# Softmax of a narrow cross attention: the subtraction of the row maximum divided between GpSimd and VectorE

**Profiler page.** The page is one execution under the profiler, slowest core; times in us unless marked ns, Lnnn a source line. Parts: engine busy times, 40 slices in busy tenths (PEclk is TensorE's granted clock), DMA queues, the critical chain, the costliest instruction groups (busy, mean ns, idle before and its releaser), DMA issues.

```text
span 941.6 us, 14717 instructions
## 1 busy us (share of the span) xinstructions
PE 668.6 (71%) x4035; PEld 482.9 (51%) x4044; DVE 637.3 (68%) x1576; ACT 398.6 (42%) x644; POOL 348.5 (37%) x677
## 2 busy tenths in 40 slices
PE   4595682689998996469999999986023657665674
PEld 2484561366565654258877778775011333333343
DVE  5384688355556554736666566655888899999995
ACT  1341330132323222135455454442236797777773
POOL 4546345012211222358999999982000000000000
PEclk9799797699999998669999999986557788778887
DMA  9584443111121112700000000000000000000001
GB/s 328 180 297 166 139 154 108 47 52 46 50 66 50 43 55 70 270 1 1 1 0 0 0 0 0 0 1 1 1 1 0 1 23 11 22 11 22 22 23 45
DMA packets 31367, 54.40 MB, mean 58 GB/s; under 512 B 4877, under 2 KB 24222, under 8 KB 30176
## 3 DMA queue, kind: packets, MB, share of 16 engines
q1 hardware_dynamic: 25184, 39.81, 12.5%
q0 software_dynamic: 5568, 13.58, 4.2%
q10 hardware_dynamic: 576, 0.55, 0.2%
HBM read 39.90 MB, written 15.89 MB: 59 GB/s over the span
## 4 chain that ended last, share of the span: by engine, by line
DVE 29%; issue 21%; PE 16%; POOL 11%; ACT 9%; DMA 6%; SPq 4%; DVEq 2%; another core or an unknown queue 1%; ACTq 1%; POOLq 0%
POOL nS L535 9%; DMA x_after_ffn<-row,niU 2%; PE bank L1103 2%; PE quad L922 2%; DVE hh L1970 2%; DMA row<-rows_by_expert 2%; DVE nS L1684 2%; SPq L411 2%; DVE ctxs L1921 2%; DVE nM L1687 2%; PE bank L1282 2%; POOL x_after_ffn L509 2%; ACT xn L672 1%; SPq L412 1%
## 5 line engine op out<-in xcount | busy, mean ns | idle before, releaser
L535 POOL TENSOR_SCALAR nS<-nS,nM 128x64 f32<-128x64 f32 x512 | 219.0, 453 | 44.3 <-DVE nM L1687 44.3
L509 POOL DMA_INDIRECT x_after_ffn<-row,niU x40 | 39.3, 983 | 171.1 <-DVE row L1585 159.2
L1282 PE MATMUL bank<-dT,hqT 128*128 128x256 bf16 x256 | 53.1, 378 | 44.5 <-ACT hqT L820 44.4
L993 PE MATMUL bank<-W2s,hidT 128*128 x320 | 75.9, 385 | 12.3 <-ACT hidT L638 12.3
L634 ACT ACTIVATE hid<-hid 128x512 f32<-128x512 f32 x40 | 25.2, 631 | 126.1 <-DVE hid L1576 120.0
L695 ACT ACTIVATE nS<-nS 128x512 f32<-128x512 f32 x64 | 40.0, 630 | 82.7 <-POOL nS L535 81.0
L976 PE MATMUL quad<-W1s,xts 128*128 x160 | 74.1, 607 | 0.0
L993 PEld LDWEIGHTS bank<-W2s,hidT 128*128 128x128 f32 x320 | 59.1, 190 | 28.4 <-issue 21.7
L1699 DVE TENSOR_TENSOR fo<-bank,boS 128x256 f32<-128x256 f32 x32 | 13.6, 424 | 80.0 <-PE bank L1103 80.0
L1087 PE MATMUL bank<-nVB,nPT 128*128 128x34 f32 x512 | 65.3, 284 | 0.0
L1087 PEld LDWEIGHTS bank<-nVB,nPT 128*128 128x128 f32 x512 | 62.2, 198 | 4.1 <-issue 0.2
(11 more groups left out here) (319 smaller groups left out, 1525.8 us busy)
## 6 DMA issues: line engine op xcount, KB each, us to landing
row<-rows_by_expert SPq DMA_DIRECT2D x44, 134.0 KB, 2.1
W1s<-in_ctxO SPq DMA_DIRECT2D x4, 1024.0 KB, 7.7
ctxs<-in_ctxT SPq DMA_DIRECT2D x4, 1024.0 KB
W1s<-in_W SPq DMA_DIRECT2D x8, 512.0 KB
W2s<-in_W SPq DMA_DIRECT2D x8, 512.0 KB
X<-x_after_ffn SPq DMA_DIRECT2D x8, 512.0 KB, 7.9
out<-yo SPq DMA_DIRECT2D x16, 256.0 KB, 2.1
b1s<-in_b SPq DMA_DIRECT2D x1, 2048.0 KB
```

Of the source, the lines that this page charges most:

```text
L509: pool.indirect_dma_start(x2_d, bass.IndirectOffsetOnAxis(ap=niU[:, h, u:u + 1], axis=0), row[h][:, u, 0:D], None, bounds_check=NT - 1, oo ...
L535: ins = pool.tensor_scalar(nS[q][:, m, :], nS[q][:, m, :], nM[q][:, m:m + 1], None, ALU.subtract)
L993: ins = pe.matmul(bank[6 + u % 2][:, 0:D], hidT[:, u % 2, c, :], W2s[:, bass.ds(ex, 1), c, :].rearrange("p o s -> p (o s)"), start=c == 0, ...
L1282: ins = pe.matmul(bank[(1, 7)[u // 2]][:, (u % 2) * D:(u % 2 + 1) * D], hqT[:, u % 2, c, :], dT[:, c, :], start=c == 0, stop=c == FT - 1)
```

**Old kernel.**

- median of three executions: 948.26 us (940.62 to 948.47)
- the profiled execution: 943.39 us, span 941.6 us
- granted TensorE clock, mean: 0.858
- PE busy over the span: 668.6 us (71%)
- DVE busy over the span: 637.3 us (68%)
- ACT busy over the span: 398.6 us (42%)
- POOL busy over the span: 348.5 us (37%)
- `nS` subtractions on POOL, L535: 512, 219.0 us in all, 453 ns each, from 392.0 to 642.4 us
- idle time of ACT before L695 (exponentials): 82.7 us, 81.0 of it ended by POOL nS L535
- idle time of POOL before L535: 44.3 us, ended by DVE nM L1687

**Computes.**

```python
q, k, v = proj(query, Wq, bq), proj(key, Wk, bk), proj(value, Wv, bv)
scores = jnp.einsum('bhqd,bhkd->bhqk', q, k) * scale
scores = scores + mask * -1000000000.0
attn = jax.nn.softmax(scores, axis=-1)
ctx = jnp.einsum('bhqk,bhkd->bhqd', attn, v)
return jnp.einsum('bsd,ed->bse', ctx, Wo) + bo
```

**Modification.** Of the 16 heads of a query tile GpSimd subtracts the maximum for the first 8, in 8 operations as before. VectorE subtracts it for the other 8 in one operation on 128 x 512 elements, issued right behind its maximum and after waiting for it. ScalarE takes VectorE's half first and then GpSimd's, each behind a semaphore of its own.

```diff
--- before.py
+++ after.py
@@ -344,6 +344,7 @@
         s_cdone = sem("s_cdone")
         s_ctx, s_bnd, s_bndT, s_flag, s_vg, s_vn = [sem(n) for n in ("s_ctx", "s_bnd", "s_bndT", "s_flag", "s_vg", "s_vn")]
         n_cb, n_xn, n_ct, n_xt, n_kv, n_kb, n_q, n_qe = [sem(n) for n in ("n_cb", "n_xn", "n_ct", "n_xt", "n_kv", "n_kb", "n_q", "n_qe")]
+        n_subv = s_sub
         n_S, n_add, n_max, n_sub, n_exp, n_pT, n_pTe, n_pv = [sem(n) for n in ("n_S", "n_add", "n_max", "n_sub", "n_exp", "n_pT", "n_pTe", "n_pv")]
         n_cn, n_cT, n_cTe, n_wo, n_fin = [sem(n) for n in ("n_cn", "n_cT", "n_cTe", "n_wo", "n_fin")]
         s_wl, s_wmx, s_war, s_wq, s_wT, s_wTe = [sem(n) for n in ("s_wl", "s_wmx", "s_war", "s_wq", "s_wT", "s_wTe")]
@@ -531,10 +532,9 @@
 
                     pool.wait_ge(n_max, b * 2 + (q + 1))
                     pool.sem_inc(s_idle, 1)
-                    for m in range(NH):
+                    for m in range(HG):
                         ins = pool.tensor_scalar(nS[q][:, m, :], nS[q][:, m, :], nM[q][:, m:m + 1], None, ALU.subtract)
-                        if m % HG == HG - 1:
-                            ins.then_inc(n_sub, 1)
+                    ins.then_inc(n_sub, 1)
 
                 def batch(b, h, last=False):
                     subtract(b, 0)
@@ -689,8 +689,8 @@
                     act.copy(ctxoT[:].rearrange("p c q -> p (c q)"), bank[0][:, 0:DC * P]).then_inc(n_cTe, 1)
 
                 def exps(b, q):
-                    for k in range(2):
-                        act.wait_ge(n_sub, b * 4 + (2 * q + k + 1))
+                    for k in (1, 0):
+                        act.wait_ge((n_sub, n_subv)[k], b * 2 + (q + 1))
                         half = nS[q][:, HG * k:HG * k + HG, :]
                         ins = act.activation(half, half, ACT.Exp)
                     ins.then_inc(n_exp, 1)
@@ -1685,6 +1685,8 @@
                        maskS[:, q, S - KW:S].unsqueeze(1).unsqueeze(1).broadcast_to([P, 4, 4, KW]), ALU.add).then_inc(n_add, 1)
                     v.wait_ge(n_add, b * 2 + (q + 1))
                     red(nM[q][:], nS[q][:], AX.X, ALU.max).then_inc(n_max, 1)
+                    v.wait_ge(n_max, b * 2 + (q + 1))
+                    tt(nS[q][:, HG:NH, :], nS[q][:, HG:NH, :], bc(nM[q][:, HG:NH], KW), ALU.subtract).then_inc(n_subv, 1)
 
                 def divide(b, q):
                     v.wait_ge(n_pv, b * 2 + (q + 1))
```

**Outcome.** Slower: a run takes 0.77% more time than it did.

The changed kernel took 949.58 us (median of 42 executions, 944.23 to 959.84), the kernel before, run beside it, 942.46 us (median of 42, 936.08 to 952.64). The ratio is 1.0077, with a 95% interval of 1.0056 to 1.0097: slower, by about 7 us. The profiled executions, at 946.57 and 943.39 us, lie closer together than the medians.

A forecast was written before the change was run, and what follows sets the result against it. The loop of VectorE and TensorE was taken to bound the attention stage: +0.32 us a batch over about 13 batches, +4 us, plus perhaps 1 to 2 us at the ends, from 948.3 to about 953 us, range 944 to 961.

The forecast's parts named there:

- The terms of the sum: Attention stage: +0.32 us a batch over about 13 batches, +4 us; first and last batches perhaps 1 to 2 us more.
- GpSimd's lateness: Attention stage: GpSimd's sixteen subtractions delay a batch once, through ScalarE's queue; halving them saves at most 1.10 us a batch.
- both insertions: VectorE's 128x512 subtraction between maximum and divide in each half lengthens the VectorE and TensorE loop, 0.71 us each with wait.
- The form of the sum: Attention batch: two VectorE subtractions added, GpSimd's delay taken off, 2 x 0.71 - 1.10 = +0.32 us.
- The first and last batches: Attention stage's ends: GpSimd is waited for less, VectorE's chain sets the pace; perhaps 1 to 2 us more.
- The strongest way to the other side: Subtraction fits into TensorE's busy time: batch towards 13.8 us, kernel about 934 us; faster by over 1% given 0.08.

**Why the prediction was right.**

It held in direction and range: 953 us was forecast from a base of 948.3 us, 949.58 us came against 942.46 us. The forecast difference was about +5 us, the measured one about +7 us (ratio 1.0077, interval 1.0056 to 1.0097). That the two times themselves lie only 3.4 us apart is in part luck: the base was 5.8 us above the 942.46 us measured beside the changed kernel, and the difference was forecast some 2 us too small. The terms of the sum, +4.2 us and 1 to 2 us, come to 953.5 to 954.5 us and not quite to 953.

**The main cause.** A half of a batch is the work on one query tile, from one row add of VectorE to the next. VectorE's subtraction of 0.69 us stands between its maximum and its divide, and TensorE's transposes, the projection and the next row add follow that divide. With this operation put in alone, GpSimd still doing all 16 heads, the kernel took 949.21 us, a ratio of 1.0094 (1.0064 to 1.0123), and a batch 15.1 to 15.2 us, against 14.87 us before and 15.14 us with the whole change. With the operation moved behind the divide the kernel took 935.28 us, a ratio of 0.9866 (0.9758 to 0.9973), and a batch 13.96 us.

**That GpSimd's lateness cost little.** It was said that GpSimd's sixteen operations, the busiest work of the stage, delayed a batch only once, by 1.10 us. With VectorE's subtraction left out and GpSimd's halved, a batch took 13.96 us, 0.91 us less. The step was right and its size 0.2 us too large: the half that GpSimd had delayed was taken to come down to about the 6.84 us of the other, and it stopped at 7.13 us, because TensorE's projection waits there, by 0.26 us, for ScalarE, which has the queries to write first. With TensorE busy 14.5 to 14.8 of 15 us in that kernel there was hardly more to win in any case.

**That both insertions lie in the loop of VectorE and TensorE.** VectorE's subtraction is put in once in each half, and both were said to lengthen the loop of row add, statistics, mask, maximum, divide, transposes and projection. This was right. The operation took 0.69 us as estimated. From the kernel without it to the changed one the halves grew from 7.13 and 6.83 to 7.57 us each, by 1.18 us together and not by 2 x 0.71 = 1.42, since the first of them had 0.3 us in which TensorE waited for ScalarE. That wait was overlooked in both terms, so that the two errors, 0.91 for 1.10 and 1.18 for 1.42, nearly cancel: +0.27 us a batch against the forecast +0.32. With 4 heads instead of 8 on VectorE, 0.42 us, the halves were 7.31 us, so the length of the operation is what counts and not its being there.

**The form of the sum.** The batch was forecast as 14.86 - 1.10 + 2 x 0.71 us, a gain and two costs added. But the parts of this change don't add: a batch is the longer of two chains. One is the loop of VectorE and TensorE, 13.96 us without the new operation and 15.14 us with it. The other, 14.87 us, goes from VectorE's maximum through GpSimd, ScalarE and the projection to the row add and on to the maximum of the next batch. It does not contain the new operation, which stands behind the maximum. Put in alone, VectorE's operation added 0.3 us a batch and not 1.4, and once it was in, halving GpSimd's work gave back less than 0.1 us (15.2 to 15.14 us). The sum came out right because 14.86 - 1.10 us is about the length of the first chain, to which the operation does add.

**The first and last batches.** They were forecast to add 1 to 2 us, as VectorE's chain sets the pace there. VectorE's chain grew by about that. From the first mask operation to the square roots of the remaining rows (L658) VectorE's chain took 404.43 - 389.3 = 15.1 us before and 405.13 - 388.5 = 16.6 us after, 1.5 us more. In the last batch one subtraction, 0.69 us, stands on the chain of waits:

```profile
639.09 1.23 DVE nM L1687
640.32 0.02 issue
640.34 0.69 DVE nS L1689
641.04 0.18 DVE rsum L1694
```

That the stage's ends grew by these 2.2 us is not shown. From the first mask operation to the first row add the profiled execution of the changed kernel took 31.4 us, the two of the kernel before 33.8 and 32.4 us; from the 28th row add to the last it took 32.1 us, the two before 33.1 and 32.1 us. Part of this is the clock: between 412 and 424 us the changed kernel ran at a granted clock of 1.00, the first execution of the kernel before at 0.72.

**What the prediction did not have.** TensorE's clock fell to 1.2 GHz for a few us in four halves of the changed kernel's trace, each some 0.8 us longer, 3.4 us in all. The prediction took the full clock throughout. In the two traces of the kernel before there was no such half; in four kernels with VectorE's operation between maximum and divide there were 4, 2, 3 and 3; in the two without it there 1 and 0. Neither the length of the loop nor TensorE's idle time orders these counts: the kernel with 4 heads on VectorE has a batch of about 14.7 us, shorter than the 14.87 us of before, and TensorE idle for about as long (1.1 us of 15), but three falls. What all thirteen falls share is their place: each began in or at the end of TensorE's matmuls for the next batch's keys, 3.1 to 3.6 us behind a row add. Why is open: with TensorE kept busy by idle transposes in front of its wait, the wait down from 13.2 to 2.7 us, three such halves remained.

So of the measured loss of 7 us the loop at full clock is shown to make 3.9 us. The falls make 3.4 us in the one profiled execution. The other executions point the same way: the mean granted clock was 0.854 in the changed kernel and 0.858 in the kernel before (means of 42 and 31 executions), and within either kernel 0.001 of it goes with 0.6 to 0.8 us, so the lower clock stands for some 2.5 to 3 us, an estimate. That leaves about 1 us or less for the ends. The times of the two profiled executions differ by 3.2 us only, because the beginning and the end of the stage ran shorter in that of the changed kernel.

**The strongest way to the other side** was that the subtraction would fit into time in which TensorE is busy anyway. It did not, for the reason given, that the transposes start right behind the divide: TensorE's wait for the divide grew from 2.5 to 13.2 us between 424 and 624 us. Behind the divide the subtraction does fit, with a batch of 13.96 us.

**What to carry to other kernels.**

The engine with the most work in a stage need not set its period: compare the halves, or steps, that its lateness touches with those that it does not; the difference, 1.1 us here, bounds what relieving it can give, and it gave 0.91 us. When work is moved to another engine, ask what follows it in that engine's order; an operation of 0.69 us ahead of the divide that TensorE waits for made the batch 15.14 us, and the same operation behind it 13.96 us. Two chains that run side by side don't add, so the cost of lengthening one and the gain of shortening the other are to be compared, not summed.

**What the runs showed of the hardware.**

TensorE's granted clock fell from full to half for a few us in the midst of steady work, with TensorE busy 13.5 to 14.8 of 15 us around it, in five of eight traces, and in neither of the two of the kernel before; each fall lengthened its half by 0.7 to 1.5 us. All thirteen falls began in or at the end of the same matmuls of the loop, those for the next batch's keys. Keeping TensorE busy in front of its longest wait did not stop them. GpSimd's subtraction of 128x64 took 487 ns on the mean in the changed kernel between 424 and 624 us, against 454 ns before, although GpSimd had half as many to do. With VectorE's subtraction left out it took 447 ns on the mean and 462 ns at the longest, in the changed kernel 835 ns at the longest, and with that subtraction moved behind the divide 509 ns on the mean and 920 ns at the longest. So the longer time goes with VectorE's new operation; it cost the loop nothing here.
